# Moving the sampling groups of a deformable convolution between the stages of a pipelined kernel

## The chip, the cores and the metric

The kernel runs on one core of a Trainium2 chip. The metric is the device time of one execution in microseconds (us). The names used below are those of the engines: PE is TensorE, DVE is VectorE, ACT is ScalarE, POOL is GpSimd, SP is SyncE, which here only issues DMAs.

## The reference

The input is `x`, 8 images of 64 channels of 96x96 float32. Four residual layers follow each other, each on a group-normalised input (32 groups, so 2 channels a group):

```python
x = x + _L0_conv_ref(_gn(x), ...)   # linear attention in chunks of 1024 pixels, then a norm
x = x + _L1_conv_ref(_gn(x), ...)   # 3x3 offset conv, clamped bilinear gather, 3x3 conv
x = x + _L2_conv_ref(_gn(x), ...)   # 3x3 conv (written as an FFT)
x = x + _L3_conv_ref(_gn(x), ...)   # cosine similarities, offsets and mask, deformable 3x3 conv
```

The last layer is the one that is sampled. From the input and its 8 cosine similarities with the neighbours a 3x3 convolution makes 9 offsets in y, 9 in x and 9 masks per pixel. Then, for every pixel and each of its 9 taps,

```python
val = g00 * (1 - wy1) * (1 - wx1) + g01 * (1 - wy1) * wx1 + g10 * wy1 * (1 - wx1) + g11 * wy1 * wx1
val = val * mask[:, None]
out = jnp.einsum('bckhw,ock->bohw', val, weight.reshape(weight.shape[0], C, KK))
```

where `g00` to `g11` are the four corner pixels around the shifted position, all 64 channels of each.

## The kernel before

Two images lie on the 128 partitions (2 x 64 channels), so there are four pairs. The program is cut into five stages, each one block in which all engines run and which ends when all are done. Stage 0 prepares pair 0: attention, offset layer, the two convolutions, cosines, offsets and masks, and from them the *meta* words of its groups (addresses of the corner pixels and the four corner weights times mask). Stages 1 and 2 (one loop) and stage 3 prepare pair p and sample pair p-1 at the same time. Stage 4 samples pair 3 and does nothing else.

A pair is sampled in 36 **groups** of 256 pixels of each image (`GROUPS`), a group in four **steps**, a step in nine gathers, one for each tap:

- POOL issues an indirect DMA for each tap (L657), `Pool` waiting ahead of each step until the buffer is free. There are two buffers (`NG = 2`), step s in buffer s % 2; the semaphore `weighted` frees them.
- DVE multiplies the gathered corners with their weights, `weigh` (L710), one operation for a step (L726). In the last stages of preparation and in stage 4 it also adds the corners itself (L728 to L733, L739 to L745).
- PE turns the product and adds the corners (L1364), ACT copies the result (L1124, L1125), PE multiplies it with the weights (L1351, after step 3), and DVE adds bias and residual, `finish` (L753, after step 1 of the next group).
- SP loads the meta words of each group ahead of it (`load_meta`, L511), two slots in turn.

In stages 1 to 3 these steps are strewn by hand between the work of the preparation. Every engine calls `steps_of(group, ..., steps)` at the same places. The tables that set the places stand at L48 to L70: 9 groups in the attention chunks, 1 in its norm, 6 and 6 in the twelve tiles of the offset layer (one group a tile, its four steps at places 0, 2, 3 and 4), 4 in the first convolution, 2 and 2 in the two loops of the second one (called sum and c2 below: PE sums rows and ACT copies them, then PE convolves and DVE adds), 2 in the cosines, 4 in the offsets.

**The tiles of the offset layer** ("deform tiles", L878 to L929) do the clamped bilinear gather of layer 1 without gathering: the offsets are small, so each of five rows `ia` picks with `copy_predicated` between neighbours and adds them with hat weights. A tile first makes the differences of neighbours (L894), then each row does, on 128x768 elements:

- `f_chosen`, `n_chosen` (L915, L916): the two predicated copies;
- `row_weight` of the row in front (L902), `accumulate` of that row (L906, from the third row on);
- `f_part` (L921), `n_part` (L924), `f_whole` (L925), `whole` (L926).

`place(ia + 1)` comes after a row and holds the sampling step that stands there. The waits inside a row are written by hand through a small class, `Chain`: `ch.own(...)` counts an instruction on the semaphore `dve_own`, `ch.after()` waits for the instruction directly in front, `ch.at(x)` waits for a given earlier one, x, and so does not wait where x has long been done. If the largest offset of a tile is too large for the five rows, a branch (L934) computes the tile slowly; it isn't taken for this input.

Of the kernel before, what the change touches and what calls it, by code (L numbers as in the profile page):

```python
# [24 lines left out]
KK = 9  # L25
# [7 lines left out]
NG = 2  # L33
# [22 lines left out]
PLACES = {0: ((), (), (), (), (), ()),  # L56
          1: (((0, 0),), (), ((0, 1),), ((0, 2),), ((0, 3),), ())}
# [3 lines left out]
CONV_PLACES = ((0,), (1, 2), (3,))  # L61

SUM_PLACES = ((0,), (), (), (1,), (), (), (2,), (), (3,), (), (), ())
# [55 lines left out]
def build(nc, x, Wqkv, Wout, b_out, gamma, beta, Woff, Wconv, b_conv, W2, b2, W3, b3, Wcm, bcm, out):  # L119
# [5 lines left out]
    with ExitStack() as ctx:  # L125
# [354 lines left out]
        def program(block, p, prepare, sample, ahead):  # L480
# [3 lines left out]
            tiles_groups = (1, 1) if sample else (0, 0)  # L484
# [6 lines left out]
            if prepare:  # L491
                x_of = lambda pair: xin[bass.ds(pair * 128, 128), :]
                x1p = x1_dram[bass.ds(p * 128, 128), :]
                x3p = x3_dram[bass.ds(p * 128, 128), :]
                metap = meta_dram[bass.ds(p * 128, 128), :]
            if sample:
# [12 lines left out]
            def _(sp):  # L509
                def load_meta(g, slot):  # L510
                    sp.dma_start(metas[:, slot, :], meta_before[:, bass.ds(g * META, META)]).then_inc(meta_loaded[slot], 16)  # L511

                def load_res(g):
                    sp.dma_start(res[:, :], x3_before[:, bass.ds(g * GN, GN)]).then_inc(res_loaded, 16)

                def store_out(g):
                    sp.wait_ge(group_added, g + 2)
                    sp.dma_start(out_before[:, bass.ds(g * GN, GN)], ob[:, :]).then_inc(out_stored, 16)
# [9 lines left out]
                if sample:  # L528
                    load_meta(0, 0)
                    group(0, 0, first=True)  # L530
                    group(1, 1)
                    ahead = G_COSINES if prepare else GROUPS - 2
# [3 lines left out]
                if not prepare:  # L536
                    group(GROUPS - 2, 0)
                    group(GROUPS - 1, 1, last=True)
                    store_out(GROUPS - 1)
                    sp.wait_ge(out_stored, 16 * (GROUPS + 1))  # L540
                    return
                if not sample:

                    pieces = cosine_weights()
                    with nc.allow_non_contiguous_dma(reason="a few hundred words, once"):
                        for dst, src in pieces:
                            sp.dma_start(dst, src).then_inc(res_loaded, 16)
                    sp.wait_ge(res_loaded, 16 * len(pieces))
# [69 lines left out]
                for q in range(PAIRS):  # L618
                    load_cosines(q, q % 2)
                    if sample and q in (3, 7):  # L620
                        g = G_OFFSETS + (q + 1) // 4
                        sp.wait_ge(weighted, g * STEPS + CREDIT)
                        load_meta(g + 1, (g + 1) % 2)
                    if sample and q in (6, 10):
                        g = G_OFFSETS + (q + 1) // 4
                        store_out(g - 1)
                        load_res(g)
                    if q in (7, 10):
                        store_meta(q // 3 - 2)
                if sample:  # L630
                    store_out(GROUPS - 2)
                    load_res(GROUPS - 1)
                store_meta(PARTS - 2)
                if sample:
                    store_out(GROUPS - 1)
                    sp.wait_ge(out_stored, 16 * (GROUPS + 1))
# [8 lines left out]
            def _(pool):  # L645
                if not sample:
                    return
                with pool.Fori(0, GROUPS // 2) as j:  # L648
# [15 lines left out]
            def _(v):  # L664
# [45 lines left out]
                def weigh(g, slot, s, sum_on_pe):  # L710
# [4 lines left out]
                    v.wait_ge(gathered[b], g * (KK * 16 * STEPS // NG) + KK * 16 * (s // NG + 1))  # L715
# [40 lines left out]
                def steps_of(g, slot, steps, sum_on_pe=True, first=False):  # L756
                    if sample:
# [6 lines left out]
                for s_, count in ((y_cp, 1), (off_read, 1), (deformed, 1), (hat_used, 2), (chosen_free, 1), (conv_added, 2), (c2_copied, 4), (c2_added, 4),  # L764
# [4 lines left out]
                    v.sem_inc(s_, count)  # L769
                if not prepare:  # L770
                    steps_of(0, 0, (0, 1, 2, 3), False, first=True)
                    ch.restart()
                    with v.Fori(1, GROUPS) as g:
                        steps_of(g, g % 2, (0, 1, 2, 3), False)
                        ch.restart()
                    finish(GROUPS - 1)
# [101 lines left out]
                for e in range(2):  # L878
                    with v.Fori(0, 6) as j:
                        t = j + 6 * e  # L880
                        y0 = j * DROWS + 48 * e

                        def place(at):

                            if at == 2:
                                v.wait_ge(max_tr, t + 1)
                                ch.own(ch.after().tensor_reduce(mxrow, ps[0:1, 7, GN:GN + 128], AX.X, ALU.max))
                            for gi, s in PLACES[tiles_groups[e]][at]:
                                steps_of(j + G_TAPS[e], (j + G_TAPS[e]) % 2, (s,))
# [20 lines left out]
                        for ia in range(2 * R + 1):  # L910
# [56 lines left out]
                for j in range(4):  # L967
                    for e in range(3):
                        q = j * 3 + e
# [21 lines left out]
                with v.Fori(0, 2) as j:  # L991
                    for e in range(12):
                        steps_of(j + G_CONV[1], (j + G_CONV[1]) % 2, SUM_PLACES[e])
                    ch.restart()
                with v.Fori(0, 2) as j:
                    for e in range(12):
                        t = j * 12 + e
                        steps_of(j + (G_CONV[1] + 2), (j + G_CONV[1]) % 2, SUM_PLACES[e])
# [636 lines left out]
```

## Time and profile before

| | us |
|---|---|
| median of 3 runs | 8690.26 |
| lowest and highest | 8682.15, 8694.11 |
| the profiled execution | 8690.2 |
| its span in the trace | 8688.5 |
| POOL busy | 5373.3 (62%) |
| DVE busy | 5470.7 (63%) |
| PE busy | 5125.1 (59%) |
| ACT busy | 2522.5 (29%) |
| mean granted TensorE clock | 0.785 |

The profiled execution is one execution; its time is that of the median of the runs to 0.1 us, and 1.7 us lie outside the span. No engine is busy for two thirds of the span, since the five stages have different limits; each has to be read by itself, in windows of the trace. POOL's busy time is that of issuing the gathers, not of the transfers. The span of stage 0 ends where the first gather of stage 1 begins, and so on.

### The profile page before, as it was taken

To read this page: it belongs to the slowest core of one execution; us is meant where nothing else is said; L and a number is where in the kernel's file an instruction comes from. 1 tells how busy PE (TensorE), PEld (TensorE's weight loads), DVE (VectorE), ACT (ScalarE), POOL (GpSimd) and SP (SyncE) were. 2 spreads that over 40 slices of the span, in tenths; PEclk is the share of its full clock that TensorE was granted. 3 is DMA by queue.
4 is the path that set the end of the run, shared out by engine and by line. 5 is a ranking of instruction groups with operands and counts; after the bars stand their busy time and mean duration, and the time that the engine had idled before them with its cause. 6 is when DMAs were issued, how large, how long until landed. Compare 5 with 4: busy or idle time off the path is not lost. (4 is left out here: it accounts for less than half of the span.)

```text
span 8688.5 us, 87034 instructions
## 1 busy us (share of the span) xinstructions
PE 5125.1 (59%) x26946; PEld 3335.9 (38%) x26946; DVE 5470.7 (63%) x6302; ACT 2522.5 (29%) x4248; POOL 5373.3 (62%) x5206
## 2 busy tenths in 40 slices
PE   4556676767767666767767667677766732222222
PEld 3333324544444435544444335444444411111111
DVE  5688556668873565678864666688854654444444
ACT  1355331235432312245522312255502300000000
POOL 0000005768877657768877657778877667777776
PEclk9877888888878878878888878888888865555555
DMA  2000023333333543333333533423343533333333
GB/s 79 22 0 0 22 85 110 111 111 90 91 115 113 163 140 104 111 106 90 92 122 110 170 126 112 125 87 91 90 127 115 168 110 113 113 113 113 113 112 104
DMA packets 443201, 887.62 MB, mean 102 GB/s; under 512 B 119072, under 2 KB 268918, under 8 KB 439924
## 3 DMA queue, kind: packets, MB, share of 16 engines
q0 software_dynamic: 248832, 679.81, 26.8%
q1 hardware_dynamic: 190708, 129.65, 5.3%
q10 hardware_dynamic: 3456, 75.50, 2.1%
q8 instruction: 120, 1.97, 0.1%
q14 instruction: 85, 0.70, 0.0%
HBM read 763.04 MB, written 121.53 MB: 102 GB/s over the span
## 5 line engine op out<-in xcount | busy, mean ns | idle before, releaser
L657 POOL DMA_INDIRECT gathered_corners<-gather_table,metas x5184 | 5365.0, 1035 | 3294.2 <-issue 2902.3
L1364 PE MATMUL ps<-ident,weighted_corners 128*128 128x128 f32 (+1 forms) x7680 | 1211.7, 328 | 1086.0 <-DVE weighted_corners L726 1085.4
L1364 PEld LDWEIGHTS ps<-ident,weighted_corners 128*128 128x128 f32 (+1 forms) x7680 | 1095.7, 166 | 1266.2 <-issue 780.2
L726 DVE TENSOR_TENSOR weighted_corners<-gathered_corners,ps 128x2304 f32<-128x2304 f32 x384 | 980.8, 2554 | 738.1 <-DMA gathered_corners<-gather_table,metas 622.6
L1124 ACT COPY sampled_by_channel<-ps 128x512 f32<-128x512 f32 x576 | 335.2, 582 | 3509.1 <-PE ps L1364 1832.8
L1444 PE MATMUL ps<-region,woff 128*128 (+2 forms) x3456 | 1237.5, 517 | 23.3 <-ACT region L1109 23.3
L1367 PE MATMUL ps<-ident,sampled 128*128 128x128 f32 (+1 forms) x960 | 232.9, 402 | 1430.1 <-DVE sampled L745 1267.0
L1444 PEld LDWEIGHTS ps<-region,woff 128*128 128x128 f32 x3456 | 692.6, 204 | 523.1 <-issue 102.5
L1367 PEld LDWEIGHTS ps<-ident,sampled 128*128 128x128 f32 (+1 forms) x960 | 156.0, 195 | 1502.1 <-issue 1351.8
L1351 PE MATMUL ps<-sampled_by_channel,w 128*64 128x256 f32 x2880 | 619.6, 425 | 0.0
L739 DVE TENSOR_TENSOR ps<-gathered_corners,ps 128x1152 f32<-128x1152 f32 x144 | 196.2, 1362 | 645.5 <-DMA gathered_corners<-gather_table,metas 644.3
L1351 PEld LDWEIGHTS ps<-sampled_by_channel,w 128*64 128x64 f32 x2880 | 367.0, 154 | 229.3 <-issue 107.0
L721 DVE COPY ps<-metas 128x144 f32 (+1 forms) x144 | 44.7, 310 | 576.2 <-DMA gathered_corners<-gather_table,metas 546.6
L1210 ACT ACTIVATE work<-work 128x768 f32<-128x768 f32 x240 | 201.5, 839 | 572.3 <-DVE region L906 572.3
L1479 PE MATMUL ps<-region,wconv 64*64 64x384 f32 x3456 | 291.7, 490 | 36.5 <-DVEq L958 33.8
L915 DVE COPY_PREDICATED work<-work 128x768 f32<-128x768 int32 x240 | 248.8, 1037 | 98.7 <-ACT work L1211 89.8
L1536 PE MATMUL ps<-region,wcm 128*64 128x384 f32 x1728 | 295.1, 489 | 0.0
L1455 PE MATMUL ps<-ident,small 128*1 128x128 f32 x96 | 28.1, 396 | 421.5 <-ACT ps L1198 421.5
L921 DVE TENSOR_TENSOR work<-work 128x768 f32<-128x768 f32 x240 | 228.6, 953 | 42.9 <-ACT work L1223 42.9
L916 DVE COPY_PREDICATED work<-work 128x768 f32<-128x768 int32 x240 | 247.1, 1029 | 0.0
L924 DVE TENSOR_TENSOR work<-work 128x768 f32<-128x768 f32 x240 | 230.0, 958 | 8.3
L926 DVE TENSOR_TENSOR work<-work 128x768 f32<-128x768 f32 x240 | 229.9, 958 | 8.3
(222 smaller groups left out, 7722.6 us busy)
## 6 DMA issues: line engine op xcount, KB each, us to landing
gathered_corners<-gather_table,metas POOLq DMA_INDIRECT x5184
x_after_layer<-region ACTq DMA_DIRECT2D x8, 4608.0 KB, 12.4
gather_table<-tabst SPq DMA_DIRECT2D x192, 192.0 KB
region<-in_x_dram ACTq DMA_DIRECT2D x12, 1536.0 KB, 10.8
region<-x_after_layer ACTq DMA_DIRECT2D x4, 4608.0 KB, 14.8
res<-x_after_layer SPq DMA_DIRECT2D x144, 128.0 KB
out_dram<-ob SPq DMA_DIRECT2D x144, 128.0 KB
indices_and_weights<-region SPq DMA_DIRECT2D x16, 810.0 KB
```

What stands on the lines that cost most here:

```text
L657: pool.indirect_dma_start(out=G[:, s % NG, k, :], out_offset=None, in_=table, in_offset=bass.IndirectOffsetOnAxis(ap=idx[:, s * KK + k:s * ...
L726: ins = ch.after().tensor_tensor(W[:].rearrange("p q (k c) -> p q k c", c=C), Gq, w4, ALU.mult)
L915: f_chosen = ch.own(v.copy_predicated(rows(f), rows(right_side).bitcast(I32), steps_x[:, ia:ia + DROWS, R + 1:R + 1 + HW]))
L916: n_chosen = ch.own(v.copy_predicated(rows(n), rows(right_side).bitcast(I32), steps_x[:, ia:ia + DROWS, R:R + HW]))
L924: n_part = ch.own(ch.after().tensor_tensor(n, near_w, n, ALU.mult))
L1124: nc.scalar.copy(VT[:, i, 0:4, 128 * t2:128 * t2 + 128], ps[:, 5, :].rearrange("p (k n) -> p k n", k=4))
L1351: mm = pe.matmul(ps[64 * i:64 * i + 64, 7, 0:GN], w3[:, k, :], VT[:, i, k, :], start=k == 0, stop=k == 4, tile_position=(0, 64 * i))
L1364: mm = pe.matmul(out_m, W[:, q, 128 * m:min(128 * m + 128, KK * C)], ident[:, :], start=q == 0, stop=q == 3, is_transpose=True)
L1367: mm = pe.transpose(out_m, V[:, s % 2, 128 * m:min(128 * m + 128, KK * C)], ident[:, :])
L1444: mm = pe.matmul(out_rows[:, top:bottom, left:right], woff[:, e, k, :], rhs, start=n == 0, stop=n == KK - 1)
L1479: mm = pe.matmul(ps[to, b + i, 0:RN], wconv[im, k, im], rhs[im], start=k == 0, stop=k == KK - 1, tile_position=(64 * i, 64 * h))
L1536: pe.matmul(ps[64 * h:64 * h + 64, e, 0:RN], wcm[:, k, :], conv_rhs(pad1_2, 1, q * (2 * ROWS) + h * ROWS, k // 3 - 1, k % 3 - 1), start=k ...
```

## The change

Five edits that belong together.

- **Places.** The tables put 8 + 8 groups in the deform tiles instead of 6 + 6: three tiles hold four groups, with 5, 5 and 6 steps, one step behind each row (places 0 to 4, and 5 in the third tile). The first convolution holds 2 groups instead of 4, the loops sum and c2 one each instead of 2. The tile loops become loops of two over three written-out tiles.
- **Own groups.** The last two groups that a stage samples (`OWN` = 34 and 35) are no longer the last two of pair p-1 but the first two of pair p, the pair that the stage itself prepares. Their meta words are taken from SBUF (`take_meta`) as soon as the first quarter of them is made. Groups 0 to 33 of a stage are groups 2 to 35 of pair p-1. Stage 0 samples its own two groups at its end, and stage 4 samples 34 groups instead of 36.
- **First meta.** A stage loads the meta words of the next stage's first group before it ends.
- **Waits in a row.** In the stages that sample, `f_part`, `accumulate` and `f_whole` wait on the operation directly in front of them; they waited on an earlier one. In stage 0, which doesn't sample in the tiles, `row_weight` and `n_part` wait on the earlier operation that they need, where they waited on the one in front.
- **Where the largest offset is turned** (one small matmul and a reduction in a tile) moves by a place or two.

```diff
-G_TAPS = (G_NORM + 1, G_NORM + 1 + 6)
-G_CONV = (G_TAPS[1] + 6, G_TAPS[1] + 10)
-G_COSINES = G_CONV[1] + 4
+TRIPLE = 3
+TAP_GROUPS = 4
+G_TAPS = (G_NORM + 1, G_NORM + 1 + 2 * TAP_GROUPS)
+G_CONV = (G_TAPS[1] + 2 * TAP_GROUPS, G_TAPS[1] + 2 * TAP_GROUPS + 2)
+G_COSINES = G_CONV[1] + 2
+OWN_GROUPS = 2
+OWN = GROUPS - OWN_GROUPS
+def triple_places():
+    steps = iter([(m, s) for m in range(TAP_GROUPS) for s in range(STEPS)])
+    return [[(next(steps),) if at < count else () for at in range(6)] for count in (5, 5, 6)]
...
-CONV_PLACES = ((0,), (1, 2), (3,))
+CONV_PLACES = ((0,), (), (1,), (2,), (), (3,))
...
+                def take_meta(group, slot):
+                    sp.dma_start(metas[:, slot, :], meta_all[:, group * META:(group + 1) * META]).then_inc(meta_loaded[slot], 16)
...
                 for q in range(PAIRS):
                     load_cosines(q, q % 2)
+                    if q == 5:
+                        sp.wait_ge(meta_made, 1)
+                        sp.wait_ge(x3_stored, 16)
...
+                        sp.wait_ge(weighted, (OWN - 1) * STEPS + CREDIT)
+                        take_meta(0, OWN % 2)
...
+                    if q == 9:
+                        sp.wait_ge(weighted, OWN * STEPS + CREDIT)
+                        take_meta(1, (OWN + 1) % 2)
...
+                sp.wait_ge(weighted, (OWN + 1) * STEPS + CREDIT)
+                take_meta(OWN_GROUPS, 0)
...
                             if ia > 0:
-                                weighted_row = row_weight(ia - 1, ch.before)
+                                weighted_row = row_weight(ia - 1, ch.before if sample else whole)
                             if ia == 0:
                                 v.wait_ge(parts_x, t + 1)
-                            f_part = ch.own(ch.at(f_chosen).tensor_tensor(f, far_w, f, ALU.mult))
+                            f_part = ch.own(ch.at(ch.before if sample else f_chosen).tensor_tensor(f, far_w, f, ALU.mult))
                             if ia > 1:
-                                accumulate(ia - 1, weighted_row)
-                            n_part = ch.own(ch.after().tensor_tensor(n, near_w, n, ALU.mult))
-                            f_whole = ch.own(ch.at(f_part).tensor_tensor(rows(f), rows(f), straight, ALU.add))
+                                accumulate(ia - 1, ch.before if sample else weighted_row)
+                            n_part = ch.own(ch.at(ch.before if sample else n_chosen).tensor_tensor(n, near_w, n, ALU.mult))
+                            f_whole = ch.own(ch.at(ch.before if sample else f_part).tensor_tensor(rows(f), rows(f), straight, ALU.add))
```

How the third row of a deform tile stands on DVE in a stage that samples, before (the semaphores `dve_own`, `hat_used` and `chosen_free` are those that DVE itself raises):

```order
L915 COPY_PREDICATED work<-work 128x768 [waits defaults]
L916 COPY_PREDICATED work<-work 128x768
L902 TENSOR_TENSOR work<-work 128x768 [waits dve_own,hats_y]
L921 TENSOR_TENSOR work<-work 128x768 [waits dve_own]
L105 REGISTER_ALU
L906 TENSOR_TENSOR region<-region,work 128x8x96 [waits hat_used]
L85 ISA
L924 TENSOR_TENSOR work<-work 128x768 [waits chosen_free]
L925 ISA [waits dve_own]
L925 TENSOR_TENSOR work<-work,region 128x768
L926 TENSOR_TENSOR work<-work 128x768 [waits dve_own]
```

The same row after the change, whose lines stand 35 further down:

```order
L950 COPY_PREDICATED work<-work 128x768 [waits defaults]
L951 COPY_PREDICATED work<-work 128x768
L937 TENSOR_TENSOR work<-work 128x768 [waits dve_own,hats_y]
L115 REGISTER_ALU
L956 TENSOR_TENSOR work<-work 128x768 [waits hat_used]
L941 TENSOR_TENSOR region<-region,work 128x8x96 [waits dve_own]
L115 ISA
L959 TENSOR_TENSOR work<-work 128x768 [waits chosen_free]
L960 ISA [waits dve_own]
L960 TENSOR_TENSOR work<-work,region 128x768
L961 TENSOR_TENSOR work<-work 128x768 [waits dve_own]
```

No operation moved; `f_part` (L956) now waits for `row_weight` (L937) in front of it, through `hat_used`, and `accumulate` (L941) for `f_part`, through `dve_own`. `f_whole` (L925, now L960) has the same kind of wait as before, but for the operation in front of it, `n_part`.

On SP, in the last part of a sampling stage, where cosines for the offset convolution are loaded (L605, L610) and meta words for the sampling (L511), stood before, from the fourth pair of rows on:

```order
L605 DMA work<-cosines 24x1x1000 [waits om_mm]
L610 DMA work<-cosines 6x1x1000 x4
L511 ISA [waits weighted]
L511 DMA metas<-indices_and_weights 128x180
L605 DMA work<-cosines 24x1x1000 [waits om_mm]
L610 DMA work<-cosines 6x1x1000 x4
```

There stands after the change, from the sixth pair of rows on (L624 and L629 are the cosines, L524 is `take_meta`):

```order
L624 DMA work<-cosines 24x1x1000 [waits om_mm]
L629 DMA work<-cosines 6x1x1000 x4
L524 DMA metas<-region 128x180 [waits tab_put1,tab_put0,weighted,x3_stored,meta_made]
L538 DMA out_dram<-ob 128x256 [waits group_added]
L533 ISA
L533 DMA res<-x_after_layer 128x256
L635 ISA [waits meta_made]
L635 DMA indices_and_weights<-region 128x1620
L624 DMA work<-cosines 24x1x1000 [waits om_mm]
```

The meta load of group 34 moved from the fourth to the sixth pair of rows, comes from SBUF, and waits for `meta_made`; the cosines of the seventh pair are queued behind it.

## Rows read from the trace of the kernel before

**Rows 1.** The page: engines, busy time, share of the span, instructions.

```profile
PE 5125.1 (59%) x26946; PEld 3335.9 (38%) x26946; DVE 5470.7 (63%) x6302; ACT 2522.5 (29%) x4248; POOL 5373.3 (62%) x5206
```

**Rows 2.** One pair, stages 1, 2, 4: count, ns min/median/max, first and last start.

```profile
L657 POOL DMA_INDIRECT gathered_corners<-gather_table,metas x1296: 940/946/2996, 1374.6 to 3225.7; - x186
L657 POOL DMA_INDIRECT gathered_corners<-gather_table,metas x1296: 942/946/3008, 3271.6 to 5122.4; - x186
L657 POOL DMA_INDIRECT gathered_corners<-gather_table,metas x1296: 942/946/962, 7049.9 to 8668.3; - x186
```

**Rows 3.** Gathers in windows (attention, tiles, stage 4): us, POOL busy, clock, DMA, GB/s.

```profile
1374.60:1786.60 412.00, 313.31 (x324) 0.87 0.38 110
1969.10:2529.90 560.80, 451.10 (x361) 0.83 0.31 91
7094.90:8669.50 1574.60, 1190.93 (x1260) 0.57 0.39 113
```

**Rows 4.** Gathers in ten tiles: POOL idle until (us, times); who waited.

```profile
  issue: 109.4, 359
...
  DVE weighted_corners L726: 15.8, 6
```

**Rows 5.** Timeline of a sampled tile: start, us, engine, line, operation, idle before it.

```profile
2201.65 0.96 DVE L902 TENSOR_TENSOR work<-work 128x768 f32<-128x768 f32 x1
2201.71 1.72 POOL L657 DMA_INDIRECT gathered_corners<-gather_table,metas  x1 [0.30 <-issue]
2202.53 0.95 DVE L921 TENSOR_TENSOR work<-work 128x768 f32<-128x768 f32 x1
2203.40 0.95 DVE L906 TENSOR_TENSOR region<-region,work 128x768 f32 x1
2203.74 1.43 POOL L657 DMA_INDIRECT gathered_corners<-gather_table,metas  x1 [0.30 <-issue]
...
2204.39 0.96 DVE L924 TENSOR_TENSOR work<-work 128x768 f32<-128x768 f32 x1
...
2205.26 0.95 DVE L925 TENSOR_TENSOR work<-work,region 128x768 f32<-128x768 f32 x1
2205.47 1.56 POOL L657 DMA_INDIRECT gathered_corners<-gather_table,metas  x1 [0.30 <-issue]
```

**Rows 6.** Windows, all engines: tiles and convolutions of stage 0, then of stage 1.

```profile
394.60:950.70 556.10, 305.85 (x878) 171.16 (x876) 454.14 (x492) 314.11 (x372) 0.00 (x0) 0.76 0.00 0
950.70:1130.40 179.70, 154.66 (x1058) 67.80 (x1058) 88.15 (x156) 38.18 (x74) 0.00 (x0) 0.86 0.07 27
1862.40:2544.50 682.10, 482.26 (x2083) 325.83 (x2081) 587.65 (x564) 347.82 (x470) 537.29 (x433) 0.83 0.31 90
2544.50:2728.50 184.00, 133.91 (x1252) 82.64 (x1254) 94.94 (x97) 11.84 (x32) 132.74 (x142) 0.86 0.43 134
2737.20:2832.40 95.20, 81.33 (x345) 51.19 (x345) 23.73 (x13) 39.67 (x88) 72.05 (x77) 0.91 0.39 113
2832.40:2931.20 98.80, 60.74 (x248) 45.65 (x248) 51.88 (x82) 5.92 (x16) 69.96 (x75) 0.76 0.37 106
```

**Rows 7.** DVE in the convolutions of stage 1: busy, mean ns, idle before, releasers.

```profile
L726 DVE TENSOR_TENSOR weighted_corners<-gathered_corners,ps 128x2304 f32<-128x2304 f32 x32 | 81.7, 2554 | 113.5 <-DMA gathered_corners<-gather_table,metas 111.5 <-PE ps L1364 0.8
```

**Rows 8.** The last operation of each quarter of the meta words, stage 0.

```profile
L1088 DVE TENSOR_TENSOR region<-region x4: 732/770/795, 1282.7 to 1353.3; 128x324 f32<-128x324 f32 x4
```

**Rows 9.** Timeline of the border between stages 1 and 2.

```profile
3268.22 1.59 SPq L511 DMA_DIRECT2D metas<-indices_and_weights  x2
...
3271.62 1.28 POOL L657 DMA_INDIRECT gathered_corners<-gather_table,metas  x1 [44.94 <-DMA metas<-indices_and_weights]
```

**Rows 10.** Cosine loads of the sixth and seventh pair of rows on SP, stage 1.

```profile
3105.86 0.66 SPq L605 DMA_DIRECT2D work<-cosines  x1
...
3118.66 0.66 SPq L605 DMA_DIRECT2D work<-cosines  x1
```

**Rows 11.** The same last operations of the meta words as in rows 8, stage 1.

```profile
L1088 DVE TENSOR_TENSOR region<-region x4: 728/742/933, 3126.3 to 3233.6; 128x324 f32<-128x324 f32 x4
```

More of the change, by code:

```diff
@@ L528, in _ @@
                 if sample:
-                    load_meta(0, 0)
                     group(0, 0, first=True)
                     group(1, 1)
-                    ahead = G_COSINES if prepare else GROUPS - 2
+                    ahead = G_COSINES if prepare else OWN - 2
                     with sp.Fori(1, ahead // 2) as j:
@@ L536, in _ @@
                 if not prepare:
[L537 to L540, printed above, removed]
+                    group(OWN - 2, 0)
+                    group(OWN - 1, 1, last=True)
+                    store_out(OWN - 1)
+                    sp.wait_ge(out_stored, 16 * (OWN + 1))
                     return
@@ L645, in _ @@
             def _(pool):
-                if not sample:
-                    return
-                with pool.Fori(0, GROUPS // 2) as j:
+                with pool.Fori(0 if sample else OWN // 2, GROUPS // 2 if prepare else OWN // 2) as j:
                     for e in range(2):
@@ L756, in steps_of @@
                 def steps_of(g, slot, steps, sum_on_pe=True, first=False):
-                    if sample:
+                    if sample or (isinstance(g, int) and g >= OWN):
                         for s in steps:
@@ L769, in _ @@
                     v.sem_inc(s_, count)
+                if sample:
+                    v.sem_inc(meta_loaded[0], 16)
+                else:
+                    for s_, count in ((weighted, OWN * STEPS), (transposed, OWN * STEPS), (vt_copied, OWN * STEPS), (proj_done, 2 * OWN),
+                                      (group_added, OWN), (out_stored, 16 * OWN), (res_loaded, 16 * OWN),
+                                      (meta_loaded[0], 16 * (OWN // 2)), (meta_loaded[1], 16 * (OWN // 2))):
+                        v.sem_inc(s_, count)
                 if not prepare:
@@ L1091, in _ @@
                     for s in ((2, 3) if h == 0 else (0, 1, 2, 3)):
-                        steps_of(h + G_OFFSETS, (h + G_OFFSETS) % 2, (s,), False)
+                        steps_of(h + G_OFFSETS, (h + G_OFFSETS) % 2, (s,), False, first=not sample and h + G_OFFSETS == OWN)
                         for part, piece in META_PLACES.get((h, s), ()):
@@ L1127, in steps_of @@
                 def steps_of(g, steps):
-                    if sample:
+                    if sample or (isinstance(g, int) and g >= OWN):
                         for s in steps:
@@ L1177, in _ @@
                 for e in range(2):
-                    with act.Fori(0, 6) as j:
-                        t = j + 6 * e
+                    with act.Fori(0, 2) as j:
+                      for u in range(TRIPLE):
+                        t = j * TRIPLE + (u + 6 * e)
                         def place(at):
-                            for gi, s in PLACES[tiles_groups[e]][at]:
-                                steps_of(j + G_TAPS[e], (s,))
+                            for m, s in PLACES[u][at] if sample else ():
+                                steps_of(j * TAP_GROUPS + (G_TAPS[e] + m), (s,))
                         off = ps[:, 0:4, 0:RN]
@@ L1247, in _ @@
                 normalize_upper(pad1_2[:, 1:1 + HW, 1:1 + HW], rows(x_flat1), xn2_ready)
-                with act.Fori(0, 2) as j:
+                for j in range(2):
                     for e in range(12):
@@ L1256, in _ @@
                         ins.then_inc(c2_copied, 1)
[L1257 to L1259 removed]
+                        steps_of(G_CONV[1], SUM_PLACES[j][e])
+                steps_of(G_CONV[1] + 1, range(STEPS))
                 root(4)
@@ L1375, in steps_of @@
                 def steps_of(g, steps, sum_on_pe=True):
-                    if sample:
+                    if sample or (isinstance(g, int) and g >= OWN):
                         for s in steps:
@@ L1462, in _ @@
                 for e in range(2):
-                    with pe.Fori(0, 4) as j:
+                    for j in range(5):
                         offset_tile(e, j, (e, j + 1))
-                    offset_tile(e, 4, (e, 5))
                     offset_tile(e, 5, (1, 0) if e == 0 else None)
@@ L1484, in _ @@
                     conv_quadrants(q)
-                    steps_of(q // 3 + G_CONV[0], CONV_PLACES[q % 3])
+                    steps_of(q // 6 + G_CONV[0], CONV_PLACES[q % 6])
                 group_mean(3, pair_avg[:, :])
                 pe.wait_ge(xn2_ready, 2)
-                with pe.Fori(0, 2) as j:
+                for j in range(2):
                     for e in range(12):
@@ L1497, in _ @@
                         mm.then_inc(c2_sum, 1)
-                        steps_of(j + G_CONV[1], SUM_PLACES[e])
+                        steps_of(G_CONV[1], SUM_PLACES[j][e])
                 pe.wait_ge(c2_copied, RT + 4)
-                with pe.Fori(0, 2) as j:
+                for j in range(2):
                     for e in range(12):
@@ L1596, in _ @@
                 def _(pool):
-                    if sample:
-                        for s in gathered:
-                            pool.wait_ge(s, KK * 16 * STEPS // NG * GROUPS)
-                        pool.dma_reset(range(gathered[0].num, gathered[-1].num + 1))
-                        for s in gathered:
-                            pool.sem_clear(s)
+                    for s in gathered:
+                        pool.wait_ge(s, KK * 16 * STEPS // NG * ((GROUPS if prepare else OWN) - (0 if sample else OWN)))
+                    pool.dma_reset(range(gathered[0].num, gathered[-1].num + 1))
+                    for s in gathered:
+                        pool.sem_clear(s)
         stage(0, prepare=True, sample=False, ahead=NP > 1)
```

108 lines of the change are left out of this document (56 added, 52 removed).

## Prediction, made before the change was run

> **What bounds the kernel now.** I read the page first: no engine is busy for more than 63% of the span [rows 1], so a bound has to be looked for stage by stage. Next I read where the gathers of each pair begin and end [rows 2]. The three stages that prepare and sample follow each other from 1374.6 to 7049.9 us, 1892 us each. Stage 0 takes the 1375 us before them, stage 4 the 1640 us behind.
>
> Where nothing disturbs it, POOL issues a gather in 0.946 us [rows 2] and starts the next 0.30 us later [rows 5], 1.25 us together: stage 4 has 1574.6 us for 1260 gathers, which is 1.250 us a gather and 45.0 us a group of 36 [rows 3]. In attention it is 45.8 us a group (412.0 us for nine). So 36 groups ask for 1620 of the 1892 us of a middle stage.
>
> In the deform tiles of the offset layer it is 56.1 us (560.8 us, ten tiles, one group each [rows 3]), and not for lack of a buffer: of POOL's idle time there 109.4 us are its own issue gaps [rows 4], and nothing else counts. The gathers themselves are longer: 361 times 0.946 would be 341.5 us, POOL was busy for 451.1 us [rows 3]; the difference, 109.6 us, is 11.0 us a tile. The timeline shows who does it [rows 5]. The gather that starts 0.06 us after the row operation L902 takes 1.72 us, and the next ones, 1.43 and 1.56 us; what each is longer than 0.946 us by is about the time that the running row operation still has. In 40 row operations a tile (two operands of 768 each) about every second one lengthens a gather by half a microsecond: that is the 11.0 us. DVE is busy for 587.65 of the 682.1 us of the tiles [rows 6], 49 us a tile.
>
> In the convolutions of stage 1 (386.7 us from 2544.5 to 2931.2) gathers bound again: eight groups at 45.0 us are 360 us, and DVE's 32 `weigh` wait 111.5 us for them [rows 7]. Without gathers the same work takes 179.7 us in stage 0, of which PE is busy for 154.66 [rows 6].
>
> **The change, part by part.** Sums are against the profiled execution, 8690.2 us (span 8688.5 and 1.7 outside it), which equals the median of the runs to 0.1 us.
>
> *Tiles, 16 groups instead of 12.* 4 x 36 = 144 more gathers at 1.25 us are 180 us a stage. The row operations stay 40 a tile, so the lengthening stays at 11.0 us a tile. Before, 432 x 1.25 + 12 x 11.0 = 672 us against 682.1 measured; the 10 us over are gaps at the entry, where DVE reached the steps too late. With a step behind every row these shrink; I take 8 off. +172 us a stage, 854 us in all or 71 us a tile. DVE's load rises by 16 `weigh` of 2.554 us, 41 us, to 52 us a tile; it has 19 us to spare, so DVE isn't late.
>
> *The waits in a row.* 13 operations a tile now wait on the one in front: five `f_part`, three `accumulate`, five `f_whole`. Unwaited, L921, L906 and L925 start 0.88, 0.87 and 0.87 us after the one in front; the waiting L924 starts 0.99 us after [rows 5]. So 13 x 0.12 = 1.6 us of DVE a tile, hidden by the 19 us. To POOL a row's burst is then longer by this, with as many operations in it: if a gather still passes only at every second one, the cost is up to 1.6 us a tile, 58 us in all; if the gaps let gathers through, it is a gain (first rival). From rows alone the bounds are +58 and -200; between them I take 0, since rows already waiting (27 of 40) are lengthened like the others [rows 5]. The Trainium skill, "VectorE: DVE Perf Modes", section "The DRAIN you can't avoid", says that a semaphore between two DVE operations costs nothing, because the pipe has to empty anyway. The trace differs, 0.99 against 0.87 us. By that rule this edit would be worth 0 in every direction, the same value as mine.
>
> *Convolutions, 4 groups instead of 8.* Four groups at 45 us are 180 us, as long as the work without gathers, so POOL no longer decides. PE's share of a group there is (133.91 + 81.33 + 60.74 - 154.66) / 8 = 15.2 us [rows 6]. 179.7 + 4 x 15.2 = 240.5 us; DVE's 16 `weigh` of 2.554 us are 41 us more, of which I put a quarter on the path, since DVE is busy for under half of these windows: 250 us. Bounds: 197 us (180 of gathers and the gaps of 17 between stretches) and 282 (all of `weigh`). 250 - 386.7 = -137 us.
>
> So a middle stage becomes longer by 172 - 137 = +35 us: the gathers that moved took 45 us each where they were, and 43 where they are, but what they leave can't close up, because the convolutions have their own floor. Three stages: +105 us.
>
> *Own groups.* In the middle stages there are 36 groups as before. Their meta words come from the first quarter, made at 3127.1 us in stage 1 [rows 11]; I see no wait for POOL in that. But SP's order puts the cosines of the seventh pair of rows, issued at 3118.66 [rows 10], behind that wait, 8 to 10 us later; the offsets that they feed are needed by DVE for the third and fourth quarter, which end 34 us apart, so I take 0, with +10 a stage as the bound. In stage 0 two groups are added at the end: the first quarter is made at 1283.5 us [rows 8], the load of the meta words takes 3.4 us (3268.22 to 3271.62 [rows 9]), 72 gathers 90 us, and from the last gather of a stage to the first of the next it is 45.9 us (3225.7 to 3271.6 [rows 2]). That gives 1422.8 instead of 1374.6; since some of this tail overlaps the last quarters I take +45, bounds +36 and +90. Stage 4 has two groups less: -90 us [rows 3].
>
> *Looser waits in stage 0.* Nine operations a tile start 0.87 instead of 0.99 us after the one in front: 9 x 0.12 x 12 = -13 us, bound 0. I take -12, as DVE (454 of 556 us [rows 6]) is not the only bound there.
>
> *First meta ahead.* The load of 3.4 us at each of four stage starts [rows 9] is done before; with the block's other start work I count -2.5 us each, -10; bound 0.
>
> *Place of the largest offset, unrolled loops*: 0, since PE is busy for 482 of 682 us in the tiles [rows 6] and waits there anyway; uncovered, 12 reductions a stage, under 5 us.
>
> Sum: 105 + 45 - 90 - 12 - 10 = +38, 8690 + 38 = **8728 us**.
>
> **Rivals.**
>
> *1. Gaps between the row operations let gathers through (faster).* If the 13 new waits leave gaps at which a waiting gather passes, the lengthening falls. For it: L925 issues an address instruction between its wait and its start, so its gap is the widest, and a gather comes 1.25 us after the one in front, not far beyond the 0.99 us of a waited row operation. Against it: rows that wait already lengthen gathers by half a microsecond [rows 5]. If half of the 11.0 us goes, it is 5.5 x 36 = -198 us: 8530 us. Break-even with before is at 38 / 36 = 1.1 us a tile; beyond that this rival decides. The Trainium skill, "SBUF — State Buffer", section "Who interferes with whom", says that a DVE instruction with two SBUF inputs contends with a GpSimd instruction that reads SBUF, through a shared read port, and that issue order decides who is blocked. The trace agrees as far as the gather's side goes (1.72 against 0.946 us); row operations beside it keep their 0.95 us. By that rule each gap is a chance for POOL to issue first, which speaks for this rival; it names no width.
>
> *2. Waits lengthen the bursts (slower).* The 1.6 us a tile fall on POOL: +58, 8786 us. For it: burst time is what gathers lose. Against it: some of the gap is usable.
>
> *3. The convolutions close up with gathers (faster).* If PE's and DVE's sampling work hides in the waits that stage 0 has there, they take 197 us: -53 x 3, 8569 us. For it: PE was idle for 102 us before. Against it: stage 0 has PE busy for 155 of 180 us with a chain of PE, ACT and DVE.
>
> *4. The own groups stall (the edit doesn't do what it says).* Cosines late by 10 us in three stages, stage 0 at +60: +45, 8773 us.
>
> **How the numbers follow.** Forecast 0.43, rival 1 0.25, rival 2 0.12, rival 3 0.10, rival 4 0.10. What a measurement of this kernel can tell from no change is 0.2%, 17 us: 8673 to 8707. The forecast's own range is 8690 to 8770, so about a quarter of it lies within 17 us and none below. Faster: 0.25 + 0.10 and a little for a weaker rival 1, 0.37. Same: 0.15. Slower: 0.48. The range runs from 8550, which leaves out the stronger half of rival 1, to 8800.
>
> **What would show it.** After, the tiles of a middle stage should take 850 to 860 us, with a group's 36 gathers at 53 us and POOL idle only for its issue gaps; mean gather length in the tiles near 1.18 us (11.0 us over 48 gathers, on top of 0.946). From the first convolution to the end of c2 it should be near 250 us, with DVE's waits for gathers mostly gone and POOL waiting for `weigh`. Stage 1 should start near 1405 to 1410 us and stage 4 last 1550 us. The prediction is wrong if the tiles come out below 800 us (rival 1: the mean gather then falls towards 1.06 us) or above 875 (rival 2), if the convolutions stay under 215 us, or if the offset part of the stage grows by over 8 us.

## The result

| | before | after |
|---|---|---|
| median of 4 runs each | 8692.19 us | 8744.56 us (8736.62 to 8748.09) |
| ratio to before, 95% interval | 1 | 1.0061 [1.0045, 1.0077] |
| span of the profiled execution | 8688.5 us | 8746.1 us |

The change made the kernel slower by 52 us, where 38 us were forecast (8728 us). The page after the change, engines with busy time and share, as in [rows 1]:

```profile
PE 5160.1 (59%) x26946; PEld 3334.8 (38%) x26946; DVE 5499.5 (63%) x6286; ACT 2521.9 (29%) x4248; POOL 5374.0 (61%) x5206
```

POOL is as busy as before: the gathers are the same 5184 and take the same time in sum, so the 58 us of span are time in which POOL doesn't issue. The gathers of the stages show where. The rows are those of all gathers of stage 0 (new), of stages 1, 2 and 3 and of stage 4, with count, shortest, median and longest in ns, first and last start; they answer to [rows 2]:

```profile
L684 POOL DMA_INDIRECT gathered_corners<-gather_table,metas x72: 942/947/1804, 1305.5 to 1399.6; - x72
```

```profile
L684 POOL DMA_INDIRECT gathered_corners<-gather_table,metas x1296: 940/946/3175, 1440.3 to 3319.4; - x186
```

```profile
L684 POOL DMA_INDIRECT gathered_corners<-gather_table,metas x1296: 940/947/3165, 3365.0 to 5244.2; - x186
```

```profile
L684 POOL DMA_INDIRECT gathered_corners<-gather_table,metas x1296: 940/947/3178, 5286.2 to 7166.9; - x186
```

```profile
L684 POOL DMA_INDIRECT gathered_corners<-gather_table,metas x1224: 940/946/962, 7196.7 to 8725.7; - x175
```

Stage 1 begins at 1440.3 us instead of 1374.6 (+66). The three middle stages, each counted to the first gather of the next, take 1924.7, 1921.2 and 1910.5 us, 81 us more than before in all, and stage 4 takes 89 us less (1549.4 after 1638.6 us to the end of the span). 66 + 81 - 89 = 58 us.

The windows of [rows 6] after the change: the tiles of stage 0, the tiles of stage 1, and its convolutions up to the last operations of c2 (us; then PE, PEld, DVE, ACT and POOL busy; granted clock, DMA share, GB/s):

```profile
397.30:975.60 578.30, 314.26 (x895) 174.60 (x897) 443.15 (x492) 314.23 (x372) 0.00 (x0) 0.76 0.01 1
1927.70:2777.10 849.40, 566.96 (x2464) 388.86 (x2463) 644.86 (x589) 359.13 (x502) 668.21 (x575) 0.82 0.33 96
2777.10:3021.50 244.40, 199.79 (x1475) 116.87 (x1473) 131.68 (x177) 50.10 (x106) 148.08 (x155) 0.91 0.35 109
```

These windows of the tiles run to the clearing behind them, those of [rows 6] only to the last operation in front of it, 2 to 3 us less. Between the same instructions it was, in the kernel before, for the tiles of stage 0 and of stage 1:

```profile
394.50:953.00 558.50, 308.24 (x894) 172.27 (x896) 454.15 (x493) 314.11 (x372) 0.00 (x0) 0.76 0.00 1
1862.20:2546.80 684.60, 484.76 (x2111) 327.01 (x2113) 587.74 (x565) 347.82 (x470) 539.18 (x435) 0.83 0.31 90
```

The reader is to see two things. In stage 1 the tiles take 849 us and the convolutions 244 us, within 6 us of what was worked out. In stage 0 the tiles take 578 us, more than the 558.5 before, though DVE, which has the same operations, is busy for 11 us less.

What DVE waited for in those tiles of stage 0 (in total, times, longest):

```profile
DVE work L950 <- ACT work L1246: 56.5, 12, 23.8
DVE small L922 <- PE ps L1490: 38.1, 11, 4.4
DVE work L956 <- ACT work L1258: 17.0, 12, 1.4
```

L922 is the reduction of the largest offset, and its 38.1 us are new. One tile of stage 0 after the change (start, us, engine, line; in brackets the idle time before it):

```profile
525.37 14.02 PE L1478 MATMUL ps<-region,woff 128*128 128x384 f32 x36 [18.95 <-ACT ps L1233]
...
535.21 0.96 DVE L961 TENSOR_TENSOR work<-work 128x768 f32<-128x768 f32 x1
...
539.32 0.38 PE L1490 MATMUL ps<-ident,small 128*1 128x128 f32 x2
...
539.63 11.93 PE L1478 MATMUL ps<-region,woff 128*128 128x384 f32 x36
539.74 0.28 DVE L922 TENSOR_REDUCE small<-ps 1x1 f32<-1x128 f32 x1 [3.57 <-PE ps L1490]
```

PE has to turn the maximum (L1490) before DVE reduces it. The reduction on DVE was moved by one or two places, but the matmul on PE by two or three: it now stands behind two or three of the four banks of the next tile's offset convolution (L1478, 18 matmuls a bank), and those start only when ACT has freed the banks. Two of them, 36 matmuls, are done at 539.3 us; DVE is there at 536.2. Where sampling stretches the tile to 70 us this costs next to nothing (3.4 us of waits in all twelve tiles of stage 1); where it doesn't, it is 3.5 us a tile.

### The profile page after: what moved, and what is told of

It reads as the page before. It is cut to its first block and busy times, and to the rows that moved or that the text cites. A ratio compares the mean times of both kernels' runs of the same rounds, so it can differ in the third digit from the quotient of the medians.

```text
span 8746.1 us, 84295 instructions
## 1 busy us (share of the span) xinstructions
PE 5160.1 (59%) x26946; PEld 3334.8 (38%) x26946; DVE 5499.5 (63%) x6286; ACT 2521.9 (29%) x4248; POOL 5374.0 (61%) x5206
## 5 line engine op out<-in xcount | busy, mean ns | idle before, releaser
L1478 PE MATMUL ps<-region,woff 128*128 128x380 f32 (+1 forms) x3456 | 1261.7, 523 | 437.8 <-ACT ps L1233 414.5
L1478 PEld LDWEIGHTS ps<-region,woff 128*128 128x128 f32 x3456 | 693.7, 205 | 954.6 <-ACT ps L1233 432.7
L1385 PE MATMUL ps<-sampled_by_channel,w 128*64 128x256 f32 x2880 | 653.3, 428 | 60.0 <-ACT sampled_by_channel L1159 60.0
L748 DVE COPY ps<-metas 128x144 f32<-128x144 f32 (+1 forms) x144 | 44.7, 310 | 551.2 <-DMA gathered_corners<-gather_table,metas 524.9
L956 DVE TENSOR_TENSOR work<-work 128x768 f32<-128x768 f32 x240 | 230.6, 961 | 59.9 <-ACT work L1258 52.5
L960 DVE TENSOR_TENSOR work<-work,region 128x768 f32<-128x768 f32 x240 | 229.7, 957 | 31.9 <-DVE work L959 30.3
```

What stands on the lines that cost most here:

```text
L956: f_part = ch.own(ch.at(ch.before if sample else f_chosen).tensor_tensor(f, far_w, f, ALU.mult))
L1385: mm = pe.matmul(ps[64 * i:64 * i + 64, 7, 0:GN], w3[:, k, :], VT[:, i, k, :], start=k == 0, stop=k == 4, tile_position=(0, 64 * i))
L1478: mm = pe.matmul(out_rows[:, top:bottom, left:right], woff[:, e, k, :], rhs, start=n == 0, stop=n == KK - 1)
```

## The experiments

All ratios are against the kernel before, run beside them on the same chip (8705 us beside the first four, 8702 beside the last three); the changed kernel is 1.0061.

**The places back, the rest kept.**

```diff
-TAP_GROUPS = 4
+TAP_GROUPS = 3
-PLACES = triple_places()
+PLACES = [[((u, 0),), (), ((u, 1),), ((u, 2),), ((u, 3),), ()] for u in range(TRIPLE)]
-CONV_PLACES = ((0,), (), (1,), (2,), (), (3,))
+CONV_PLACES = ((0,), (1, 2), (3,))
...
-                            if at == MAX_PLACE[u] + 1:
+                            if at == 2:
```

> The changed kernel with the places of before (6 + 6 groups in the deform tiles, 4 in the first convolution, 2 and 2 in sum and c2, the largest offset turned at place 0), but with own groups, the first meta ahead and the new row waits. Theory (the move costs what POOL can't fill in the convolutions): a middle stage gets shorter by some 28 us, back to 1895 us, and stage 0 by about 20 to 35 us, as the wait for the largest offset goes: 8745 - 84 - 28 = about 8633 us, 0.7% below before. Rival (the move itself is neutral and the added time comes from the own groups or the unrolled loops): 8745 us less only stage 0's 20 us, 8725 us.

Measured: 0.9903 [0.9888, 0.9918], 84 us below before. The span is 8615.8 us. Tiles of stage 0, tiles of stage 1, convolutions with c2 of stage 1:

```profile
395.70:937.20 541.50, 309.26 (x895) 172.89 (x898) 443.00 (x492) 314.26 (x372) 0.00 (x0) 0.77 0.01 1
1889.00:2576.00 687.00, 479.82 (x2095) 323.28 (x2097) 600.84 (x564) 347.20 (x470) 534.46 (x437) 0.83 0.30 91
2576.00:2962.20 386.20, 278.50 (x1848) 180.34 (x1840) 182.33 (x215) 66.68 (x141) 279.70 (x293) 0.84 0.40 125
```

The tiles are back at 687 us and the convolutions at 386, the numbers of [rows 6] to 5 us, and the rival, by which the move was neutral, falls. 0.7% below before were expected, 1.0% came. What is left on top of the kernel before are the own groups, the first meta ahead, the row waits of both kinds and the written-out loops; together they make the kernel faster than both, and the experiments below tell some of them apart.

**The largest offset early in stage 0.**

```diff
-                            if at == MAX_PLACE[u] + 1:
+                            if at == (MAX_PLACE[u] + 1 if sample else 2):
...
-                        if at == MAX_PLACE[j % TRIPLE]:
+                        if at == (MAX_PLACE[j % TRIPLE] if sample else 0):
```

> The changed kernel, only that in stage 0, which doesn't sample in the tiles, the largest offset is turned at place 0 and reduced at place 2, as before. Theory (DVE's 38 us of waits for that matmul are what made stage 0's tiles 20 us longer): stage 0's tiles fall from 578 us to 540 to 550 us, the whole to 8710 to 8717 us. Rival (the loosened row waits or the unrolled loops made them longer): they stay above 565 us and the whole above 8730 us.

Measured: 1.0013 [1.0004, 1.0022], by the ratios 0.5% or 42 us less than the changed kernel. The tiles of stage 0:

```profile
395.80:937.10 541.30, 308.79 (x895) 172.81 (x897) 442.91 (x492) 314.23 (x372) 0.00 (x0) 0.77 0.01 1
```

578.3 to 541.3 us, 37 us, against 38.1 us of waits, of which none are left. That settles the tiles of stage 0: with the matmul where it was they are 17 us shorter than before (558.5 us), and moving it gave back twice that.

**The old waits in a row.**

```diff
-f_part = ch.own(ch.at(ch.before if sample else f_chosen).tensor_tensor(f, far_w, f, ALU.mult))
+f_part = ch.own(ch.at(f_chosen).tensor_tensor(f, far_w, f, ALU.mult))
...
-accumulate(ia - 1, ch.before if sample else weighted_row)
+accumulate(ia - 1, weighted_row)
...
-f_whole = ch.own(ch.at(ch.before if sample else f_part).tensor_tensor(rows(f), rows(f), straight, ALU.add))
+f_whole = ch.own(ch.at(f_part).tensor_tensor(rows(f), rows(f), straight, ALU.add))
```

> The changed kernel with f_part, accumulate and f_whole waiting on the earlier operation in every stage, as before. Theory (the 13 waits are near neutral for POOL): within 15 us of 8745 us, a tile of a middle stage within 0.4 us of 69.9 us. Rival 1 of the prediction (the gaps let gathers through, and hide that the tiles would have been much longer): over 8800 us, more than 1.5 us a tile. Rival 2 (waits lengthen the bursts): 8690 us, 1.6 us a tile less.

**Only the new waits**, the same edit the other way round in the kernel before:

> The kernel before with only the new row waits (f_part, accumulate and f_whole wait on the operation in front in the stages that sample). Theory (near neutral, and DVE still keeps up with 49 us of work in 56 us a tile): 8690 us plus or minus 20. Rival 1 (gaps let gathers through): below 8650 us. Rival 2 (bursts are longer, 1.6 us a tile): 8740 us or more.

Measured: 1.0050 [1.0036, 1.0064] for the old waits in the changed kernel, 0.9994 [0.9985, 1.0003] for the new waits in the kernel before. Neither differs from its partner beyond the intervals. Gathers in ten tiles of stage 1, from the start of the second to that of the twelfth (us, POOL busy, count), of the changed kernel, of the changed kernel with the old waits, of the kernel before with the new waits, and of the kernel before:

```profile
2002.20:2703.20 701.00, 555.72 (x477) 0.83 0.33 97
```

```profile
2000.90:2699.00 698.10, 552.88 (x477) 0.83 0.33 97
```

```profile
1931.70:2488.00 556.30, 436.88 (x360) 0.84 0.31 91
```

```profile
1931.00:2487.80 556.80, 447.71 (x359) 0.84 0.31 91
```

Busy time less 0.946 us for each gather is 104.5, 101.6, 96.3 and 108.1 us, so 10.4, 10.2, 9.6 and 10.8 us a tile. (The window of [rows 3] is not cut at tiles; it gave 11.0.) With 16 groups in the tiles the waits do nothing that can be told. With 12 they take 1.2 us a tile off the gathers, but nothing of it is left in a tile: 55.6 us after 55.7. What POOL waited for in these ten tiles shows where it went, first with the new waits, then in the kernel before:

```profile
POOL gathered_corners L657 <- DVE weighted_corners L726: 13.1, 11, 1.4
```

```profile
POOL gathered_corners L657 <- DVE weighted_corners L726: 0.6, 2, 0.3
```

The 12 us that the gathers of ten tiles gained, POOL then waited for `weigh` to free a buffer. As numbers both rivals on the waits fall: there is no gain of 5.5 us a tile, and no loss of 1.6.

**Fewer row operations:**

```diff
-f_part = ch.own(ch.at(ch.before if sample else f_chosen).tensor_tensor(f, far_w, f, ALU.mult))
+f_part = ch.before if sample else ch.own(ch.at(f_chosen).tensor_tensor(f, far_w, f, ALU.mult))
...
-n_part = ch.own(ch.at(ch.before if sample else n_chosen).tensor_tensor(n, near_w, n, ALU.mult))
+n_part = ch.before if sample else ch.own(ch.at(n_chosen).tensor_tensor(n, near_w, n, ALU.mult))
```

> The changed kernel without f_part and n_part in the tiles of the stages that sample: 30 of 40 row operations a tile are left, and the multiplications with far_w and near_w are not done. Gathers, weigh and all else stay. Theory (it is the row operations that lengthen gathers, one gather for every second operation, about 10.5 us a tile): the lengthening falls to a quarter less, 7.9 us a tile, a tile from 70.6 to 68 us, 2.6 x 36 = 95 us in all, to about 0.995 of the kernel before. Rival (gathers are longer for another reason in the tiles, the DMA traffic or PE's and ACT's work, or the tiles are bound by DVE): by less than 30 us in the one case; by 10 x 1.0 us a tile, 360 us, in the other.

Measured: 0.9920 [0.9905, 0.9935]. Ten tiles:

```profile
1995.30:2663.70 668.40, 523.07 (x478) 0.85 0.34 102
```

523.07 - 478 x 0.946 = 70.9 us, 7.1 us a tile instead of 10.4; a tile takes 66.8 instead of 70.1 us. 3.3 us a tile where 2.6 were expected, and the span is 124 us shorter than the changed kernel's (36 tiles of 3.3 us are 119). What shortens the tile is what the gathers lose less, to 0.1 us. With 10 us less work a tile, DVE would have shortened it by 10 us if it were the bound. Gathers in the tiles are longer because of the row operations: with a quarter fewer of them the lengthening is a third less.

**Stage 0 with its old waits**, in the kernel with the old places:

```diff
-weighted_row = row_weight(ia - 1, ch.before if sample else whole)
+weighted_row = row_weight(ia - 1, ch.before)
...
-n_part = ch.own(ch.at(ch.before if sample else n_chosen).tensor_tensor(n, near_w, n, ALU.mult))
+n_part = ch.own(ch.at(ch.before).tensor_tensor(n, near_w, n, ALU.mult))
```

> The kernel with the places of before and the own groups (e1_old_places), but with row_weight and n_part waiting on the operation in front in stage 0 too, as in the kernel before. Theory (the loosened waits are worth 17 us: the tiles of stage 0 fell from 558 to 541 us): 17 us more than e1_old_places, stage 0's tiles at 558 us, and still 0.992 of the kernel before. Rival (the tiles of stage 0 fell for another reason, the unrolled loops): within 4 us of e1_old_places, 541 us.

Measured: 0.9936 [0.9922, 0.9949]; the tiles of stage 0:

```profile
395.60:961.20 565.60, 312.62 (x896) 174.38 (x898) 454.45 (x493) 314.33 (x372) 0.00 (x0) 0.76 0.01 2
```

565.6 after 541.5 us: the loosened waits are worth 24 us, more than the 17 expected, and 7 us more than before stay. DVE's waits hold 6 of them, against the kernel before: 3.3 us more at the start of a tile (19.8 after 16.5) and 2.8 more for ACT (56.6 after 53.8). What causes them was not tried; the written-out loops are the other edit there. This kernel has the own groups, the first meta ahead and the new waits on top of the kernel before; against the kernel with the waits alone (0.9994) it is 0.9936, so the own groups and the first meta bring some 50 us, with the 7 us of stage 0 counted against them. Two groups less shorten stage 4 by 86 us here, and two groups more lengthen stage 0 by 44 from the end of its tiles to the first gather of stage 1 (465.8 after 421.6 us). They cost less there since they run beside the last preparation: in the changed kernel these gathers start from 1305.5 to 1399.6 us, and the last operations of the four quarters of meta words (L1123) from 1301.1 to 1407.4.

**Half of the statistics early**, in the kernel with the old places:

```diff
-                finish(GROUPS - 1)
                 if ahead:
-                    statistics_of_x(1 if sample else 2)
+                    statistics_of_x(1 if sample else 2, range(9))
+                finish(GROUPS - 1)
+                if ahead:
+                    statistics_of_x(1 if sample else 2, range(9, 18))
```

> e1_old_places with half of the statistics of the next pair's input (9 of 18 bn_stats of 0.7 us) ahead of the last finish of a stage, where DVE waits 6.4 us for PE's last projection, and not behind it. Theory (the end of a stage is a chain on DVE: last weigh, finish, statistics): 6.4 us less at each of three borders, 19 us in all, about 0.988 of the kernel before. Rival (the end is set by SP's last stores or by the semaphores that are cleared behind it): no difference to e1_old_places, 0.990.

Measured: 0.9893 [0.9878, 0.9908], not to be told from 0.9903. The first gather of stage 2, with POOL's idle time before it, first with the old places, then with the statistics early:

```profile
3292.19 0.95 POOL L684 DMA_INDIRECT gathered_corners<-gather_table,metas  x1 [41.50 <-DVEq L798]
```

```profile
3291.71 0.95 POOL L684 DMA_INDIRECT gathered_corners<-gather_table,metas  x1 [37.21 <-DVEq L798]
```

The border is shorter by 4.3 us where 6.4 were expected, 13 us over three borders; the span is 6.8 us shorter. The direction is that of the theory; whether it is a gain stays open at this size. It is the fastest version that was run, 0.989 of before.

## Why the prediction was right

Right in direction and, at 52 us for 38, near in size. That it is so near is in part luck: stage 0 was missed by 36 us, and the middle stages by 16 the other way. The terms of the middle stages and of the own groups held; the two small terms of stage 0 were mis-sized, one of them for a wrong reason, and the first meta gave less than was put down for it. Of the signs that were named ahead, one did not come: stage 1 starts at 1440.3 us and not at 1405 to 1410.

- *Tiles*: +172 us a stage forecast, 849.4 - 684.6 = +165 measured. The lengthening stayed at 10.4 us a tile with a third more gathers, so the sum of gathers at 1.25 us and a fixed loss a tile holds. DVE now waits for gathers; before, it did so for 15.8 us in ten tiles [rows 4]. What it waited for in the tiles of stage 1 after the change:

```profile
DVE weighted_corners L753 <- DMA gathered_corners<-gather_table,metas: 77.6, 34, 4.0
```

- *Convolutions*: -137 us a stage, measured -139 from the clearing behind the tiles to the first product of the cosines, before and after:

```profile
2546.80:2940.00 393.20, 276.86 (x1836) 180.47 (x1828) 181.50 (x215) 66.56 (x141) 280.23 (x295) 0.84 0.40 121
```

```profile
2777.10:3031.70 254.60, 200.38 (x1477) 117.37 (x1475) 137.94 (x191) 54.84 (x109) 148.08 (x155) 0.89 0.36 112
```

  POOL no longer decides there. What POOL and PE waited for after the change, from the first convolution to the end of c2:

```profile
POOL gathered_corners L684 <- DVE weighted_corners L753: 48.4, 10, 15.5
POOL gathered_corners L684 <- issue: 44.6, 145, 0.7
PE ps L1398 <- DVE weighted_corners L753: 32.4, 8, 9.8
```

  These 48 us of idle POOL are the price of the move in another form: the tiles lengthen by what the gathers ask, the convolutions shorten only to their own floor. The sum came out, its parts less so: by the trace PE is busy for 45 us more than without gathers (199.79 after 154.66), 11 us a group and not 15.2, and it waits 32 us for `weigh`, of which 10 had been counted. These err in opposite directions, so that the sum is so close is in part luck. The lower bound of 197 us, also the price of the third rival, took 17 us of gaps, where [rows 6] show 8.7.

- *A middle stage*: +32 us forecast (35, less 2.5 for the first meta), +27 measured. Own groups there: 0 forecast; from the first quarter of meta words to the next stage's first gather it is 146.8 us (3218.2 to 3365.0) after 145.3 [rows 2, 11]. The cosines behind SP's wait do come later (3221.34 us, 23.6 us after the ones in front, 12.8 in [rows 10]), and the last quarter is late by only 2 us (109.4 us behind the first, 107.3 in [rows 11]).

```profile
L1123 DVE TENSOR_TENSOR region<-region x4: 732/750/758, 3218.2 to 3327.6; 128x324 f32<-128x324 f32 x4
```

```profile
3197.76 0.66 SPq L624 DMA_DIRECT2D work<-cosines  x1
3219.01 0.55 SPq L524 DMA_DIRECT2D metas<-region  x1
3221.34 0.73 SPq L624 DMA_DIRECT2D work<-cosines  x1
```

- *Own groups in stage 0*: +45 forecast, +43 measured from the end of its tiles to the first gather of stage 1 (464.7 after 421.6 us).
- *First meta*: -2.5 us at each of four starts forecast. The first gather no longer waits for the load of its meta words, but for DVE, which raises the semaphore of that load (L798) at the start of its block:

```profile
3365.05 0.94 POOL L684 DMA_INDIRECT gathered_corners<-gather_table,metas  x1 [44.65 <-DVEq L798]
```

  From the last gather of stage 1 to the first of stage 2 it is 45.6 us after 45.9 [rows 2], at the next two borders 42.0 after 43.7 and 29.8 after 29.3. No border shows 2.5 us.
- *Stage 4*: -90 forecast, -89 measured.
- *Waits in a row*: 0 forecast, and two experiments give nothing that can be told from 0. The reason given for 0, that a waiting row lengthens gathers like another, is only half of it: both rivals act and cancel (last section).
- *Looser waits in stage 0*: -12 forecast; -24 by the experiment that puts them back.
- *Place of the largest offset*: "0, since PE is busy for 482 of 682 us in the tiles [rows 6] and waits there anyway; uncovered, 12 reductions a stage, under 5 us". This step failed: it cost 37 us. The cover was read in the wrong stage. The 482 of 682 us are of stage 1, and the edit also acts in stage 0, where a tile takes 46 us and not 57. And the price of uncovering was taken as the reduction's own duration, where it is what is queued on PE ahead of the matmul that the reduction waits for: two or three banks of 18 matmuls, of which two take 14 us.

So stage 0 was forecast at +30 and came out at +66, and the middle stages at +97 and came out at +81: +36 and -16 against the forecast, which leaves the 20 us between 38 and the 58 of the spans.

## What to carry to other kernels

Work that is moved between stages costs its own pace where it arrives and gives back only what the place that it leaves can close up: read the floor of that place from a stage that does the same work alone. A loss that belongs to the work already there (so much for each of its operations) doesn't grow with what is moved in beside it. And an edit to code that several stages share has to be priced in each of them, the shortest one first, with all that is queued in front of the producer.

## What the hardware showed that was not expected

The DVE row operations, with two operands in SBUF, lengthen POOL's gathers by about the rest of the one that is running, and are hardly lengthened themselves (0.96 us in the mean in the tiles of stage 1, 0.95 in those of stage 0, the predicated copies apart). A gather that starts with the operation, to some 0.03 us, passes. In the changed kernel's tile the gather at 2273.17 starts 0.04 us ahead of a row operation and takes 0.94 us; the next, 0.20 us after one, takes 1.57:

```profile
2273.17 0.94 POOL L684 DMA_INDIRECT gathered_corners<-gather_table,metas  x1 [0.30 <-issue]
2273.21 0.96 DVE L960 TENSOR_TENSOR work<-work,region 128x768 f32<-128x768 f32 x1 [0.17 <-DVE work L959]
2274.21 0.96 DVE L961 TENSOR_TENSOR work<-work 128x768 f32<-128x768 f32 x1
2274.41 1.57 POOL L684 DMA_INDIRECT gathered_corners<-gather_table,metas  x1 [0.30 <-issue]
```

`weigh`, which has one operand in SBUF and the other, the weights (`ps`), in PSUM, doesn't lengthen them. A gather in the midst of it:

```profile
2279.81 2.55 DVE L753 TENSOR_TENSOR weighted_corners<-gathered_corners,ps 128x2304 f32<-128x2304 f32 x1
...
2280.89 0.94 POOL L684 DMA_INDIRECT gathered_corners<-gather_table,metas  x1 [0.30 <-issue]
```

In the ten tiles of the changed kernel 61 gathers begin and end during a `weigh`, and the longest takes 0.95 us.

The same ten tiles show why the waits are worth nothing. Counted are the gathers of over 1.05 us, with the mean by which they are over 0.946:

| ten tiles of stage 1 | gathers | longer | by, us |
|---|---|---|---|
| changed kernel | 476 | 158 | 0.67 |
| with the old waits | 477 | 174 | 0.58 |
| kernel before, new waits | 359 | 145 | 0.65 |
| kernel before | 358 | 176 | 0.61 |
| fewer row operations | 477 | 109 | 0.66 |

With the new waits more gathers pass, as the first rival has it, and each of the others loses more, as the second has it. In the changed kernel the two cancel; in the kernel before the first is larger, and POOL's waits for `weigh` take the gain. How large each is differs from kernel to kernel: with the places put back, the same new waits and the written-out loops it is 162 of 360, by 0.64 us.

Looser waits between DVE operations were worth more than expected in stage 0's tiles: nine a tile, 24 us over twelve tiles, 0.22 us each if it is shared out evenly, where the starts in [rows 5] differ by 0.12. DVE's busy time fell by 11 of the 24 us; where the rest beyond the 0.12 comes from was not tried.
